# GpSimd takes the weight splits and the residual rows from VectorE, and VectorE's per-batch work is cut in pieces

**Profiler page.** How to read it: one execution, slowest core, us unless ns; L and a number is a source line. 1 busy time by engine, 2 the same in 40 slices (tenths; PEclk the granted TensorE clock), 3 DMA queues, 4 the chain that set the end, 5 groups by cost and what they waited for, 6 DMA issues and landing times.

```text
span 2016.0 us, 51262 instructions
## 1 busy us (share of the span) xinstructions
PE 1942.5 (96%) x17288; PEld 1678.7 (83%) x17288; DVE 1740.9 (86%) x4144; ACT 1614.4 (80%) x5095; POOL 1330.9 (66%) x1975
## 2 busy tenths in 40 slices
PE   5889999999999999999999999999999999999996
PEld 5777888888888888888888888888888888888885
DVE  6889888888888888888888888888888888888875
ACT  4877888888888888888888888887888878888774
POOL 6666666577666767558666676756766667665753
PEclk8999999999999999999999999999999999999999
DMA  5111112112211122212121121222122121221344
GB/s 190 59 51 38 53 49 75 49 61 68 89 59 54 61 72 82 72 48 80 59 79 59 60 84 43 87 68 66 61 70 79 51 69 62 69 90 49 100 132 149
DMA packets 84562, 145.99 MB, mean 72 GB/s; under 512 B 9808, under 2 KB 63184, under 8 KB 84176
## 3 DMA queue, kind: packets, MB, share of 16 engines
q1 hardware_dynamic: 78160, 125.93, 19.6%
q0 software_dynamic: 6144, 16.79, 2.5%
HBM read 102.05 MB, written 40.63 MB: 71 GB/s over the span
## 4 chain that ended last, share of the span: by engine, by line
PE 81%; DVE 12%; issue 4%; ACT 2%; POOL 1%; DMA 0%; DVEq 0%; POOLq 0%
PE ps_g L780 36%; PE ps_g L902 12%; PE ps_g L913 11%; PE ps_s L861 9%; PE ps_g L842 5%; DVE neg_max L1104 3%; PE ps_g L861 2%; PE ps_s L856 2%; DVE prob L1116 1%; PE ps_g L856 1%; PE ps_g L807 1%; DVE acc L1069 1%; DVE qk_sin L1088 1%; PE ps_g L789 1%; DVE xn L996 1%
## 5 line engine op out<-in xcount | busy, mean ns | idle before, releaser
L541 POOL TENSOR_TENSOR qk_rot<-qk_cos,qk_sin 128x128 f32<-128x128 f32 x1024 | 443.7, 463 | 596.1 <-PE ps_g L842 591.6
L780 PE MATMUL ps_g<-w_qkv,xn_t 128*128 128x384 f32 (+1 forms) x3072 | 638.1, 351 | 7.2 <-DVE w_qkv L1206 4.8
L780 PEld LDWEIGHTS ps_g<-w_qkv,xn_t 128*128 128x128 f32 x3072 | 524.6, 190 | 31.3 <-issue 22.6
L547 POOL TENSOR_TENSOR rms_inv<-ss,neg_half 128x8 f32<-128x8 f32 x256 | 422.8, 1651 | 0.0
L654 ACT ACTIVATE prob_t<-ps_g 128x512 f32<-128x512 f32 (+2 forms) x768 | 394.0, 533 | 31.5 <-PE ps_g L902 28.5
L646 ACT ACTIVATE prob<-ps_s,neg_max 128x512 f32<-128x512 f32 (+2 forms) x768 | 416.7, 565 | 0.1
L902 PE MATMUL ps_g<-ident,prob 128*128 128x128 f32 x2560 | 369.8, 275 | 28.5 <-DVE x_cols_s L1060 9.3
L902 PEld LDWEIGHTS ps_g<-ident,prob 128*128 128x128 f32 x2560 | 297.3, 141 | 56.7 <-DVE prob L1116 26.0
L552 POOL TENSOR_TENSOR qk_rot<-qk_rot,rms_inv 128x256 f32<-128x256 f32 x512 | 324.2, 654 | 20.1
L913 PE MATMUL ps_g<-prob_t,v 128*64 128x512 f32 (+3 forms) x2048 | 304.0, 439 | 9.8 <-ACT prob_t L654 9.5
L1104 DVE TENSOR_REDUCE neg_max<-ps_s 128x2 f32<-128x1024 f32 (+2 forms) x384 | 308.3, 858 | 0.0
(11 more groups left out here) (117 smaller groups left out, 3033.8 us busy)
## 6 DMA issues: line engine op xcount, KB each, us to landing
w_tile<-w_dram SPq DMA_DIRECT2D x120, 512.0 KB, 3.5
x_rows_s<-x_dram SPq DMA_DIRECT2D x120, 128.0 KB, 2.1
y_dram<-y_rows_s SPq DMA_DIRECT2D x120, 128.0 KB, 1.7
xin<-in_x SPq DMA_DIRECT2D x16, 512.0 KB, 4.6
out<-acc SPq DMA_DIRECT2D x15, 512.0 KB, 5.0
w_dram<-w_tile SPq DMA_DIRECT2D x8, 512.0 KB, 2.9
x_dram<-xn SPq DMA_DIRECT2D x2, 1920.0 KB, 17.8
y_back<-in_expert_t SPq DMA_DIRECT2D x8, 256.0 KB, 3.7
```

What stands on the lines that cost most here:

```text
L541: r = pool.tensor_tensor(rot[:, :, a, :], cos[:, :, a, :], sin[:, :, 1 - a, :], ALU.add)
L547: pool.tensor_tensor(rms_inv[:, ts[0]:ts[-1] + 1, :], ss[:, ts[0]:ts[-1] + 1, :], neg_half[:, :, :], ALU.pow).then_inc(s_pool_self, 1)
L780: r = pe.matmul(ps, lhs(a, c), rhs(b, c), start=(c == parts[0] and (a, b) == TERMS[0]), stop=(c == parts[-1] and (a, b) == TERMS[-1]))
```

**Starting point.**

| what | value |
|---|---|
| median of 3 runs | 2018.47 us |
| profiled execution | 2017.82 us, span 2016.0 us |
| TensorE busy | 1942.5 us, 96% |
| VectorE busy | 1740.9 us, 86% |
| ScalarE busy | 1614.4 us, 80% |
| GpSimd busy | 1330.9 us, 66% |
| chain of waits that ended last | TensorE 81%, VectorE 12%, issue 4%, ScalarE 2%, GpSimd 1% |

**Task.**

```python
xn = layernorm(x)                       # per row, no weights
# attention
q, k, v = split(xn @ wqkv.T)            # 16 heads of 64
q, k = rope(rmsnorm(q, q_w)), rope(rmsnorm(k, k_w))
attn = softmax(causal(q @ k.T * 64 ** -0.5))
a = (attn @ v) @ wo.T
# one expert of eight per row
chosen = argmax(xn @ gate_w.T)
f = xn + expert_w[chosen] @ xn          # per row
out = x + a + f
```

**Patch.** GpSimd, instead of VectorE, computes the low parts of the output projection's and the experts' weights, and the residual rows `x + xn`, these in two halves, in the first two units of each batch. ScalarE makes the high parts at the beginning of a unit and no longer at its end. The statistics of the next batch stand in units 2 and 3 of a batch (before: all in unit 4), its normalisation in units 4 and 5 (before: unit 5), the choice of experts in unit 7 and unit 0 of the following batch (before: unit 7). The ranks of a group are made one unit later, the slot search is cut in three parts over two units, and the scatters come one unit later; the last group is an exception. The scatters now count on one semaphore per batch of the group. VectorE still adds the gathered expert rows. `find_first` is the first half of the old `find_slots`; `find_top` and `mark_chosen` are the two halves of `choose`.

```diff
--- before.py
+++ after.py
 GROUP = 2
 DEPTH = 3
 LAST = (1, 1, 1, 2, 2, 2, 3, 3, 3, 4, 4, 4, 5, 5, 5)
-STATS_PAIR = 4
-NORM_PAIR = 5
+STATS_PAIR = 3
+NORM_PAIR = 4
 XT_PAIR = 6
 START_PAIR = 1
 CHOOSE_PAIR = 7
...
 
         def ranks_in(u):
 
-            return batch_of(u) // GROUP if live(u) and u % (GROUP * PAIRS) == PAIRS - 1 else None
+            if u == U - PAIRS - 1:
+                return G - 1
+            return batch_of(u) // GROUP if live(u) and u % (GROUP * PAIRS) == PAIRS and u < U - PAIRS else None
 
         def slots_in(u):
-            return ranks_in(u - 1)
+            return G - 1 if u == U - PAIRS else ranks_in(u - 1) if u < U - PAIRS else None
 
         @lru_cache(None)
         def sorted_tiles(u):
...
                 if i >= DEPTH:
                     sp.wait_ge(s_xs_t, i - DEPTH + 1)
                     sp.wait_ge(s_expert, i - DEPTH + 1)
-                sp.wait_ge(s_scattered, 16 * GT * (g + 1))
+                for n in range(GROUP):
+                    sp.wait_ge(s_scattered[n], 16 * NT * (g + 1))
                 sp.dma_start(x_rows_s[:, i % DEPTH, :], x_dram[g % 2][s * P:(s + 1) * P, :])\
                     .then_inc(s_xs_loaded[i % DEPTH], 16)
                 sp.wait_ge(s_tiles, g + 1)
...
                         sp.dma_start(we_raw[:, u % 2, :, :], expert_t[:, :, u + 2, :]).then_inc(s_we_loaded[u % 2], 16)
                 b = batch_of(u)
                 if live(u) and pair_of(u) == START_PAIR and b + 1 < B:
-                    sp.wait_ge(s_x_free, b + 1)
+                    sp.wait_ge(s_x_free, 2 * (b + 1))
                     sp.dma_start(xin[:, :, :], x_rows[b + 1]).then_inc(s_x_loaded, 16)
                 if u == E + 2:
                     for i in range(DEPTH):
...
                     pool.wait_ge(s_zeroed, 32)
                 for t in ts:
                     pool.indirect_dma_start(x_dram[g % 2], bass.IndirectOffsetOnAxis(ap=slot_i[:, g % 2, t:t + 1], axis=0),
-                                            xn[:, t // NT, t % NT, :], None).then_inc(s_scattered, 16)
+                                            xn[:, t // NT, t % NT, :], None).then_inc(s_scattered[t // NT], 16)
 
             def gather_rows(b, ts):
                 g, half = divmod(b, GROUP)
...
                     pool.indirect_dma_start(gathered(b)[:, t, :], None, y_dram[g % 2],
                                             bass.IndirectOffsetOnAxis(ap=at, axis=0)).then_inc(back_sem(b)[0], 16)
 
+            def split_weights(n):
+
+                pool.wait_ge(s_split_hi, n + 1)
+                pool.tensor_tensor(w_out[:, 1, n, :], wo_raw[:, n, :], w_out[:, 0, n, :].bitcast(F32), ALU.subtract)\
+                    .then_inc(s_wo_split, 1)
+                pool.tensor_tensor(w_tile[:, n % 2, 1, :, :], we_raw[:, n % 2, :, :], w_tile[:, n % 2, 0, :, :].bitcast(F32),
+                                   ALU.subtract).then_inc(s_we_split, 1)
+
+            def start_rows(b, half):
+
+                rows = slice(half * NT // 2, (half + 1) * NT // 2)
+                if b >= 4 and half == 0:
+                    pool.wait_ge(s_out_stored[b % 2], loads(b - 4))
+                if half == 0:
+                    pool.wait_ge(s_xn_pe, b + 1)
+                if b < 4 and half == 0:
+                    pool.wait_ge(s_w_free, 6)
+                pool.tensor_tensor(acc[:, b % 4, rows, :], xin[:, rows, :], xn[:, b % GROUP, rows, :], ALU.add)\
+                    .then_inc(s_x_free, 1)
+
             def unit(u):
                 if live(u + 1):
                     rotate(u + 1, 2)
...
                     scale(u + 1, (2, 3)).then_inc(s_scaled, 1)
                 if live(u) and pair_of(u) == STATS_PAIR and batch_of(u) + 1 < B:
                     row_deviations(batch_of(u) + 1)
+                if 0 <= u < E:
+                    split_weights(u)
+                if live(u) and pair_of(u) in (0, START_PAIR):
+                    start_rows(batch_of(u), pair_of(u))
                 if scatters(u):
                     scatter_rows(*scatters(u))
                 for b, ts in gathers(u):
...
                 if live(u - 1):
                     take_pt(u - 1, 2, 1)
                     scale_probs(u - 1, 3)
+                if 0 <= u < E:
+                    split_weights(u)
                 if live(u):
                     softmax(u, 0)
                 for i in tiles_before(u):
...
                 if live(u + 2):
                     take_qkv(u + 2, 2)
                     take_qkv(u + 2, 3)
-                if 0 <= u < E:
-                    split_weights(u)
                 if live(u):
                     take_pt(u, 2, 0)
 
...
                 r.then_inc(s_dve_self, 1)
                 dve.wait_ge(s_dve_self, seen(s_dve_self))
 
-            def row_stats(b):
-                if b >= 1:
+            def row_stats(b, ts):
+                if b >= 1 and ts.start == 0:
                     dve.wait_ge(s_x_loaded, 16 * b)
-                for t in range(NT):
+                for t in ts:
                     r = dve.bn_stats(ln_stat[:, t, :], xin[:, t, :])
                 own(r)
+
+            def row_means(b):
                 for t in range(NT):
                     r = dve.bn_aggr(ln_mv[:, t, :], ln_stat[:, t, :])
                 own(r)
                 dve.tensor_scalar(ln_ve[:, :], ln_mv[:, :, 1], LN_EPS, None, ALU.add).then_inc(s_var_pool, 1)
 
-            def normalise_x(b):
-                dve.wait_ge(s_rstd_dve, b + 1)
-                if b == 1:
-                    dve.wait_ge(s_zeroed, 32)
-                if b >= GROUP:
-
-                    dve.wait_ge(s_scattered, 16 * GT * (b // GROUP))
-                for t in range(NT):
+            def normalise_x(b, ts):
+                if ts.start == 0:
+                    dve.wait_ge(s_rstd_dve, b + 1)
+                    if b == 1:
+                        dve.wait_ge(s_zeroed, 32)
+                    if b >= GROUP:
+
+                        dve.wait_ge(s_scattered[b % GROUP], 16 * NT * (b // GROUP))
+                for t in ts:
                     r = dve.tensor_scalar(xn[:, b % GROUP, t, :], xin[:, t, :], ln_mv[:, t, 0:1], ln_rstd[:, t:t + 1],
                                           ALU.subtract, ALU.mult)
-                r.then_inc(s_xn_pe, 1)
+                if ts.stop == NT:
+                    r.then_inc(s_xn_pe, 1)
 
             def take_xt(b):
                 for c in range(NC):
...
                     dve.tensor_tensor(xn_t[:, 1, c, :], ps_g[xt_bank(b, c)][:, :],
                                       xn_t[:, 0, c, :].bitcast(F32), ALU.subtract).then_inc(s_xt_lo, 1)
 
-            def start_rows(b):
-
-                if b >= 4:
-                    dve.wait_ge(s_out_stored[b % 2], loads(b - 4))
-                dve.tensor_tensor(acc[:, b % 4, :, :], xin[:, :, :], xn[:, b % GROUP, :, :], ALU.add).then_inc(s_x_free, 1)
-
-            def choose(b):
+            def find_top(b):
                 dve.wait_ge(s_gate, NT * (b + 1))
                 for t in range(NT):
                     r = dve.max(top[:, t, :], scores_g[:, t, :])
...
                 for t in range(NT):
                     r = dve.max_index(top_i[:, t, :], top[:, t, :], scores_g[:, t, :])
                 own(r)
+
+            def mark_chosen(b):
                 own(dve.tensor_copy(chosen[:, :], top_i[:, :, 0]))
                 at = b % GROUP * NT
                 for t in range(NT):
...
                 own(dve.tensor_tensor(earlier[:, :, :], before[:, :, :], tiles_of_e[:, :].unsqueeze(1).to_broadcast([P, E, E]),
                                       ALU.mult))
                 own(dve.tensor_reduce(first_tile[:, :], earlier[:, :, :], AX.X, ALU.add))
+
+            def find_slots(g):
+
                 own(dve.scalar_tensor_tensor(slot_of_e[:, :, :], first_tile[:, :].unsqueeze(1).to_broadcast([P, GT, E]),
                                              float(P), rank[:, 0:GT, :], ALU.mult, ALU.add))
                 own(dve.tensor_tensor(slot_of_e[:, :, :], slot_of_e[:, :, :], onehot[:, :, :], ALU.mult))
...
                 b, i = batch_of(2 * group), g_bank(u, "proj")
                 rows = slice(2 * half, 2 * half + 2)
                 dve.wait_ge(s_proj, u - 2)
+                if pair_of(2 * group) == 0:
+                    dve.wait_ge(s_x_free, 2 * b + half + 1)
                 if u >= 5:
 
                     dve.wait_ge(s_proj_added, u - 4)
...
                 if u == -1:
                     low_weights(2)
                     low_weights(3)
-                if live(u) and batch_of(u) + 1 < B and pair_of(u) == NORM_PAIR:
-                    normalise_x(batch_of(u) + 1)
-                if live(u) and batch_of(u) + 1 < B and pair_of(u) == STATS_PAIR:
-                    row_stats(batch_of(u) + 1)
+                if live(u) and batch_of(u) + 1 < B:
+                    b = batch_of(u) + 1
+                    if pair_of(u) == STATS_PAIR - 1:
+                        row_stats(b, range(0, 2))
```

(45 more changed lines are left out.)

**Effect.** The edit hardly moved the run time (-0.25%).

The changed kernel took 2013.76 us, median of 14 runs (2011.20 to 2015.92), against 2018.49 us for the kernel before. The ratio is 0.9975, with a 95% interval of 0.9968 to 0.9982: it is faster, by about 5 us and not by 22. The profiled execution took 2012.00 us, with a span of 2010.2 us.

A forecast was written before the change was run, and what follows sets the result against it. The prediction took TensorE as the bound, with VectorE close behind. It summed 13 us from the first eight units and 9 us from the others to 22 us: 2018.5 - 22 = 1996 us, 8 times in 10 between 1983 and 2010 us.

The forecast's parts named there:

- The low halves of the weights leave VectorE in eight units, for 13 us: First eight units: moving two subtractions off VectorE's chain shortens TensorE's waits, 1.6 us per unit, 13 us in all.
- Residual rows and pieces give 9 us in the other units: Fifteen batches: additions leaving VectorE and work cut in pieces, 0.6 us per batch each, about 18 us, half counted: 9 us.
- GpSimd has 592 us of idle time to hide the new work in: GpSimd: at most 0.93 plus 1.85 us of new work per unit hides in its 592 us of waiting for TensorE's transposes.
- What moves to GpSimd is off VectorE's path: VectorE: subtractions of 1.8 us per unit leave the chain, and each batch's 1.214 us residual addition leaves VectorE.
- The strongest way to the other side: GpSimd's in-order work delays query and key rows, SyncE blocks: 2 us in 15 batches, 30 against 22, 2026 us; slower 0.06.
- The part with the scattered rows: SyncE: the slot search, one unit later, lets it stand before the scattered rows; priced within the 30 us.

**Why the prediction was wrong.**

The main cause of the measured outcome is the place of GpSimd's first residual addition. Put behind the rotation of the unit after next, with everything else of the change as it is, the kernel takes 1985.06 us; put where the change has it, ahead of that rotation, 2013.76 us. That place costs 28.7 us, most of the 33 us by which the kernel with the addition late is faster than the kernel before. The step of the prediction that failed is the one on the units behind the first eight, forecast to give 9 us: its sum priced the work that leaves VectorE and put at nothing what the same work costs on GpSimd, in waits and in the VectorE instructions beside it.

- *The low halves of the weights leave VectorE in eight units, for 13 us.* The mechanism was right, the size too large. With the splits alone moved the kernel took 2009.75 us against 2018.07 us, 8.3 us less. 1.6 us per unit is what units 1 to 3 gave (1.4, 1.6, 1.6 us); units 5 and 7, in which a whole normalisation or choice stood, gave 0.3 and -0.1 us. In the change as a whole, the first 16 units gained 12.9 us.
- *Residual rows and pieces give 9 us in the other units.* This step failed in its sign. Between unit 16 and unit 111 the change lost 4.0 us, and behind them another 4.2 us. The pieces by themselves were worth more than forecast: the splits and the pieces with the additions kept on VectorE took 1990.69 us, so the pieces gave some 19 us, and the additions on GpSimd, well placed, 5.6 us more (1985.06 us). The forecast, halved, had 0.3 us per batch for each of the two. For the addition that is near what it gave where it was well placed (5.6 us for 16 batches is 0.35 us), and for the pieces it is a quarter of it (19 us are 1.2 us per batch).
- *GpSimd has 592 us of idle time to hide the new work in.* The sum was true and proved nothing. That idle time lies ahead of the rotation of the unit after next, where GpSimd waits for TensorE's transposes, and in most units the addition fitted into it. It did not in the six first units of a batch whose buffer was still being stored: there GpSimd stood 29.5 us in all, and its rotation came late. I had counted the durations on GpSimd and had not asked for what each new instruction waits, nor when the store that it waits for is issued: 9.1 us after the rows were ready, because SyncE stood before a tile's store.
- *What moves to GpSimd is off VectorE's path.* It is not, where the two run side by side. In one unit VectorE's scaling of 512 probabilities took 1366 ns with an addition beside it and 486 ns in the kernel with the addition late, and VectorE's busy time rose by 8.9 us although 34 us of work had left it. The prediction had no term for this.
- *The strongest way to the other side*, at 2026 us, named GpSimd's order of work ahead of its rotation. That was the mechanism in units 32, 48, ..., 112, where TensorE waited 1.7 to 2.3 us for it, but not in the other first units of a batch. The part with the scattered rows did come about on SyncE, whose waits for them grew from 164.7 to 264.0 us in the waits view, but it did not reach TensorE, whose waits for an expert tile's columns ahead of its transposes fell from 9.3 to 5.0 us. With a price of 2 us in 15 batches I had 30 us for it. That this is near the 28.7 us which the placing cost is luck, as they were made up otherwise: about 1.8 us in six batches, and the rest from falls of the clock and from the slower scaling. And I set it against the gain as an alternative, when both happened in the same kernel.

Where the 28.7 us lie is seen in the lengths of the units, between the profiled executions of the changed kernel and of the one with the addition late, which differ by 26.6 us. The six units with a store (32, 48, ..., 112) give 11.0 us; three units right behind them, which ran in part at half clock, 4.9 us; units 16, 24, 40, ..., 104 and those right behind them, which have no store to wait for, 8.5 us; the first 16 units 3.6 us; the start and the last units take 1.4 us back. With SyncE's store of the output moved ahead of the tile store and nothing else, the kernel took 2004.51 us, 9.3 us less than the changed kernel; with the addition late only in the batches that wait for no store it took 1998.80 us, 15.0 us less. Both sums hold falls of the clock that did not come, so they do not add up to the whole. With the store early, the units with a store stayed at 16.1 us instead of 14.9 us, as the addition still ran beside VectorE. In the units without a store the slower scaling does its harm only where VectorE's marking of the chosen experts also stands ahead of it: they took 16.6 us with both, and 15.7 us with either the addition or the marking elsewhere.

**What to carry to other kernels.**

Before work is given to an engine with idle time, find where in its order that idle time lies, and put the work behind the instruction that others wait for, not ahead of it. For each wait that the moved instruction brings along, look up when its release is really issued: a store can leave 9 us after its data are ready if its queue stands in order before something else. VectorE and GpSimd are not independent (1366 against 486 ns for one scaling here), so a move between them is priced with the instruction of VectorE that will run beside it.

**What the runs showed of the hardware.**

TensorE's clock came down behind some of the stalls at the end of the units with a store. In the changed kernel, in windows from 1009 us on (us, busy us of TensorE, its weight loads, VectorE, ScalarE, GpSimd, then clock, DMA share, GB/s):

```profile
1009.00:1013.00 4.00, 4.00 (x36) 4.00 (x35) 3.96 (x10) 3.72 (x12) 1.07 (x1) 1.00 0.50 178
1013.00:1017.00 4.00, 2.41 (x17) 2.12 (x15) 1.96 (x4) 3.18 (x10) 3.52 (x6) 1.00 0.23 64
1017.00:1019.00 2.00, 1.32 (x28) 1.34 (x30) 1.85 (x6) 0.00 (x0) 2.00 (x3) 0.91 0.01 4
1019.00:1021.00 2.00, 2.00 (x22) 2.00 (x18) 1.09 (x2) 0.37 (x1) 1.92 (x5) 0.50 0.03 8
1021.00:1023.00 2.00, 2.00 (x15) 1.88 (x14) 1.93 (x3) 1.01 (x6) 2.00 (x4) 0.74 0.00 0
1023.00:1025.00 2.00, 2.00 (x13) 1.17 (x13) 0.23 (x2) 2.00 (x8) 1.92 (x4) 1.00 0.36 108
```

TensorE waited 2.3 us in one piece for VectorE's rotary product, 1.6 us of it before 1017 us and 0.7 us behind, and then the granted clock was 0.50, which is 1.2 instead of 2.4 GHz, for some microseconds. Unit 65 took 16.4 us where its like take 14.8 us. The same happened in units 81 and 113, about 1.6 us each, so some 5 us of the loss in the profiled execution are the clock's. It came behind three of the six stalls, those of 2.3, 1.9 and 1.9 us, and not behind those of 1.7, 1.8 and 1.8 us. But with the addition late only where no store is waited for, it came behind one stall of 2.3 us and not behind another of the same length, so the length of the stall alone does not decide it. In the 14 runs the kernel took 2011.20 to 2014.15 us where the mean granted clock was 0.991 or higher and 2014.68 to 2015.92 us where it was 0.989 or 0.990. The clock record of the kernel with the addition late shows no such fall between 60 and 1960 us.

VectorE's instructions on eight elements suffer as well. The four marking instructions took 1.08 us in one unit of the changed kernel and 2.53 us in the kernel with the store first, where GpSimd's scaling and addition ran beside them; the first of the four in the changed kernel, with nothing beside it, took 231 ns, and the last of the four with the store first, beside the addition, 1314 ns.
